# Rewriting the order of work in a nine-unit FP32 layer kernel: first unit by token tile, row statistics earlier and without GpSimd, stores on ScalarE's DMA queue, four buffers for product 4

**Profiler page.** The page is one execution under the profiler, slowest core; times in us unless marked ns, Lnnn a source line. Parts: engine busy times, 40 slices in busy tenths (PEclk is TensorE's granted clock), DMA queues, the critical chain, the costliest instruction groups (busy, mean ns, idle before and its releaser), DMA issues.

```text
span 852.1 us, 8833 instructions
## 1 busy us (share of the span) xinstructions
PE 774.1 (91%) x3462; PEld 602.6 (71%) x3462; DVE 530.1 (62%) x659; ACT 335.6 (39%) x414; POOL 77.2 (9%) x129
## 2 busy tenths in 40 slices
PE   2499887799985998989998999999999999999997
PEld 2376765578753786768887888787777787777873
DVE  4577955757376564789678889857444535453432
ACT  1446735355324444342346335523323240424121
POOL 2010402411304112001000000000000000000000
PEclk9989998999996999999999999999999999999999
DMA  9324244342552434544676564520252324010500
GB/s 361 140 111 161 100 179 128 113 148 112 185 163 73 147 112 162 183 152 148 209 277 227 212 210 173 197 75 20 105 197 74 123 78 161 36 50 1 199 0 2
DMA packets 26969, 117.20 MB, mean 138 GB/s; under 512 B 3392, under 2 KB 3632, under 8 KB 19760
## 3 DMA queue, kind: packets, MB, share of 16 engines
q1 hardware_dynamic: 26928, 116.65, 37.8%
HBM read 95.60 MB, written 37.77 MB: 157 GB/s over the span
## 4 chain that ended last, share of the span: by engine, by line
PE 57%; DVE 14%; DMA 11%; issue 8%; ACT 6%; POOL 3%; SPq 0%; DVEq 0%; ACTq 0%; POOLq 0%
PE main L842 18%; PE main L843 17%; PE main L844 17%; DMA rows<-x 5%; DMA bc<-mv_d 3%; ACT rows L794 2%; DMA wl4f<-wB 1%; POOL mvu L715 1%; DMA wl6f<-wB 1%; POOL nm L716 1%; PE spare L924 1%; PE lgp L924 1%; ACT rows L796 1%; DMA mv_d<-mvs 1%; DVE x0f L983 1%
## 5 line engine op out<-in xcount | busy, mean ns | idle before, releaser
L983 DVE TENSOR_TENSOR s<-s,main 128x512 f32<-128x512 f32 x72 | 48.6, 683 | 78.4 <-PE main L844 78.4
L794 ACT ACTIVATE rows<-rows 128x1024 f32<-128x1024 f32 x24 | 25.3, 1053 | 57.3 <-DMA rows<-x 57.3
L983 DVE TENSOR_TENSOR u<-u,main 128x512 f32<-128x512 f32 x36 | 24.1, 683 | 35.8 <-PE main L844 35.8
L786 ACT ACTIVATE u<-u 128x512 f32<-128x512 f32 x32 | 20.1, 629 | 62.2 <-DVE u L983 62.2
L796 ACT ACTIVATE rows<-rows,nm 128x1024 f32<-128x1024 f32 x24 | 27.6, 1151 | 31.5 <-POOL nm L716 31.5
L786 ACT ACTIVATE s<-s 128x512 f32<-128x512 f32 x32 | 20.0, 629 | 50.9 <-DVE s L983 50.9
L983 DVE TENSOR_TENSOR u<-s,main 128x512 f32<-128x512 f32 x36 | 24.5, 684 | 24.7 <-PE main L844 24.5
L786 ACT ACTIVATE rows<-rows 128x512 f32<-128x512 f32 x16 | 10.1, 632 | 72.6 <-DVE rows L983 72.6
L771 ACT ACTIVATE s<-main 128x512 f32<-128x512 f32 x36 | 20.7, 594 | 40.9 <-PE main L844 23.0
L715 POOL TENSOR_SCALAR mvu<-acs 128x1 f32<-128x1 f32 x24 | 15.0, 627 | 188.0 <-ACT rows L794 188.0
L786 ACT ACTIVATE u<-main 128x512 f32<-128x512 f32 x32 | 19.0, 596 | 32.1 <-PE main L844 32.0
(11 more groups left out here) (673 smaller groups left out, 2451.0 us busy)
## 6 DMA issues: line engine op xcount, KB each, us to landing
out<-x SPq DMA_DIRECT2D x31, 512.0 KB, 6.4
rows<-x SPq DMA_DIRECT2D x26, 512.0 KB, 5.6
H_d<-u SPq DMA_DIRECT2D x32, 256.0 KB, 3.0
H_d<-stage SPq DMA_DIRECT2D x16, 256.0 KB, 3.1
H_d<-s SPq DMA_DIRECT2D x16, 256.0 KB, 3.3
rows<-xh_d SPq DMA_DIRECT2D x16, 256.0 KB, 5.6
x6f<-H_d SPq DMA_DIRECT2D x4, 1024.0 KB, 5.6
w2f<-w2T SPq DMA_DIRECT2D x2, 2048.0 KB, 10.4
```

Of the source, the lines that this page charges most:

```text
L786: ins = eng.activation(dst, src, ACT.Silu)
L794: eng.activation(row_buf(r), row_buf(r), ACT.Copy, accum_out=acs[:, b, 0:1]).then_inc(s_st1, 1)
L983: return eng.tensor_tensor(o, a, b, op)
```

**Timings so far.**

- median of 3 runs: 855.65 us (853.0 to 856.98)
- profiled execution: 853.91 us, span 852.1 us
- TensorE (PE) busy: 774.1 us, 91%
- VectorE (DVE) busy: 530.1 us, 62%
- ScalarE (ACT) busy: 335.6 us, 39%
- GpSimd (POOL) busy: 77.2 us, 9%
- mean granted TensorE clock: 0.968
- DMA: 117.20 MB, mean 138 GB/s

**Task.**

```python
xn = _layernorm(x)
# recurrence branch
g = sigmoid(einsum('btd,ed->bte', u, gate_w) + gate_b); u_g = u * g
aa = tanh(a); d_eff = d + mean(u_g, axis=1) @ d_lr_u @ d_lr_v / rank
s = G * cumsum(b * u_g / G_safe);  y = c * s + d_eff * u_g
# routed branch
route_probs = softmax(xr @ wr.T); routes_k, indices_k = top_k(route_probs, 2)
gates = routes_k / sum(routes_k)
h = silu(xr @ w1.T); h = silu(h @ w3.T); h = h @ w2.T
for k in range(TOP_K):
    out = out.at[indices_k[:, k]].add(gates[:, k:k + 1] * h)
return x + s * silu(out)
```

**Modification.**

- The list of unit 0 is new. The first product (i = 0) is now done in two halves of 256 tokens (`MP`), each as soon as two token tiles are transposed. Token tiles 1, 4, 5, 6 and 7 get their row statistics from ScalarE (`NS`) and not from VectorE's `bn_stats`. Product 2's operand is formed by token tile (`TQ`, `HQ`, `LZ`), and two sums of weights move to GpSimd (`SP`).
- For units 1 to 3 each ROW load is issued two STAT steps ahead of its use, and ScalarE computes the negative mean itself (`squares`) where it waited for GpSimd. GpSimd turns four tiles of sums into mean and deviation at once (`MVC`). The statistics come earlier in the list, and each half of a unit has a broadcast buffer of its own (`bcs`).
- `ST` is issued by ScalarE and not by SyncE.
- Results of product 4 go into one of the nine places (`"o"`, four tiles) and not into `stage` (two tiles), which is gone.
- Only the logits are gathered in units 0 to 3; the choice of experts (`RM`, `RD`, `RB`) is made once for all tokens in unit 4.

```diff
+def lo_place(n, i):
+    return "l2" if n == 0 and i == 2 else LO_PLACE[i]
...
         if n == 0:
-            for t in range(4, 8):
-                at(0, 0, t - 4, "NA", t)
-                at(0, 0, t - 4, "NB", t)
-                at(0, 0, t - 4, "TR", t)
-                at(0, 0, t - 4, "TE", t, 0)
-                at(0, 0, t - 4, "TE", t, 1)
+            at(0, 1, 0, "TR", 6)
+            at(0, 1, 0, "TE", 6, 0)
+            at(0, 1, 0, "TE", 6, 1)
+            at(0, 1, 0, "TQ", 2)
+            at(0, 1, 1, "TR", 7)
+            at(0, 1, 1, "TE", 7, 0)
+            at(0, 1, 1, "TE", 7, 1)
...
+            at(0, 2, 0, "WH", 0, 3)
+            at(0, 2, 0, "WO", 0, 3)
+            at(0, 2, 0, "T", 0, 1)
+            at(0, 2, 0, "T", 0, 3)
+            at(0, 2, 1, "HI", 0, 3)
+            at(0, 2, 1, "T", 0, 4)
...
         else:
-            at(n, -5, 0, "XL", n, "a")
-            at(n, -4, 0, "XL", n, "c")
-            at(n, -2, 0, "XL", n, "b")
+            at(n, -4, 0, "XL", n, "a")
+            at(n, -3, 0, "XL", n, "c")
+            at(n, -2, 2, "XL", n, "b")
             at(n, 0, 0, "XL", n, "d")
+            first = n == 1
+            at(n, *((-1, 0) if first else (-2, 0)), "HI", n, 0)
+            at(n, *((-1, 0) if first else (-2, 2)), "LO", n, 0)
+            at(n, *((-1, 3) if first else (-1, 0)), "HI", n, 1)
+            at(n, *((-1, 3) if first else (-1, 1)), "LO", n, 1)
             if ln:
-                at(n, -2, 0, "LN", n, "a")
-                at(n, -1, 0, "LN", n, "c")
-                at(n, 0, 0, "LN", n, "b")
+                at(n, *((-2, 1) if first else (-4, 3)), "LN", n, "a")
+                at(n, *((-1, 0) if first else (-3, 2)), "LN", n, "c")
+                at(n, *((0, 0) if first else (-1, 3)), "LN", n, "b")
                 at(n, 0, 2, "LN", n, "d")
-                for b in "ac":
-                    at(n, 0, 1, "LQ", n, b)
-                for b in "bd":
-                    at(n, 1, 1, "LQ", n, b)
-            at(n, -2, 2, "HI", n, 0)
-            at(n, -2, 3, "LO", n, 0)
-            at(n, -1, 2, "HI", n, 1)
-            at(n, -1, 3, "LO", n, 1)
-        if n < GATE:
-            at(n, 0 if n else 1, 3, "LE", 2 * n)
-            at(n, 1, 0 if n else 3, "RA", 2 * n)
-            at(n, 2, 1, "RT", 2 * n)
-            at(n, 2, 3, "RB", 2 * n)
...
-        if n + 1 < GATE:
-            when = ((0, 0), (0, 2), (1, 2), (2, 2), (3, 2), (4, 1), (4, 3), (5, 2)) if n else (
-                (2, 0), (2, 2), (3, 0), (3, 2), (4, 0), (4, 2), (5, 1), (5, 3))
-            for t, w in enumerate(when):
-                r = (n + 1) * 8 + t
-                at(n, *w, "ROW", r)
-                at(n, *w, "STAT", r)
-            at(n, 4, 2, "MV", 2 * (n + 1))
-            at(n, 6, 2, "MV", 2 * (n + 1) + 1)
-            at(n, 4, 3, "BC", 2 * (n + 1))
-            at(n + 1, 0, 0, "BC", 2 * (n + 1) + 1)
+                at(n, *((0, 0) if first else (-1, 1)), "LQ", n, "a")
+                at(n, *((0, 0) if first else (-1, 1)), "LQ", n, "c")
+                at(n, 1, 1, "LQ", n, "b")
+                at(n, 1, 1, "LQ", n, "d")
+                c = 2 * n
+                at(n, *((0, 2) if first else (-1, 3)), "LE", c)
+                at(n, *((1, 0) if first else (0, 2)), "RA", c)
+                at(n, 2, 0, "RT", c)
+                at(n, 1, 3, "LE", c + 1)
+                at(n, 2, 0, "RA", c + 1)
+                at(n, 4, 0, "RT", c + 1)
+            at(n, 0, 1, "T", n, 1)
+            at(n, 0, 3, "T", n, 2)
+            at(n, 0, 3, "T", n, 4)
+            at(n, 1, 0, "HI", n, 2)
+            at(n, 1, 1, "LO", n, 2)
+            at(n, 1, 1, "T", n, 3)
...
+        if 0 < n < GATE:
+            if n == 1:
+                when = [(0, i, j) for i, j in ((2, 0), (2, 0), (2, 2), (3, 0), (3, 2), (4, 0), (4, 2), (5, 0))]
+            else:
+                when = [(n - 1, i, j) for i, j in ((-1, 0), (-1, 2), (0, 1), (0, 3), (1, 2), (2, 2), (3, 2), (4, 1))]
+            for t, (m, i, j) in enumerate(when):
+                r = n * 8 + t
+                at(m, i, j, "STAT", r)
+                if r < 8 * GATE - 2:
+                    at(m, i, j, "ROW", r + 2)
+                if t % 4 == 3:
+                    k = 4 * i + j
+                    at(m, *divmod(k + 2, 4), "MVC", 2 * n + t // 4)
+                    at(m, *divmod(k + 5, 4), "MV", 2 * n + t // 4)
+                    at(m, *divmod(k + 5, 4), "BC", 2 * n + t // 4)
 
...
+    for g in range(4):
+        at(GATE, 3 + g, 0, "RM", g)
+    at(GATE, 6, 1, "RD", 0)
+    at(GATE, 6, 3, "RB", 0)
...
-    steps = [("ROW", 0), ("ROW", 1), ("WL", 0, 2, "11"), ("ROW", 2), ("ROW", 3), ("WL", 0, 6, "12"), ("CST", 0),
-             ("ROW", 4), ("ROW", 5), ("ROW", 6), ("ROW", 7), ("WL", 0, 4, "22"), ("WL", 0, 3, "21"),
-             ("NA", 0), ("NA", 1), ("NB", 0), ("TR", 0), ("TE", 0, 0), ("NA", 2), ("NB", 1), ("TR", 1), ("TE", 1, 0),
-             ("NA", 3), ("NB", 2), ("TR", 2), ("TE", 2, 0), ("WH", 0, 0), ("WO", 0, 0), ("NB", 3), ("TR", 3), ("TE", 3, 0),
-             ("TE", 0, 1), ("TE", 1, 1), ("WH", 0, 1), ("WO", 0, 1), ("TE", 2, 1), ("TE", 3, 1)]
+    steps = [("ROW", 0), ("ROW", 1), ("ROW", 2), ("WL", 0, 2, "11"), ("ROW", 3), ("ROW", 4), ("ROW", 5), ("WL", 0, 6, "12"),
+             ("ROW", 6), ("ROW", 7), ("WL", 0, 4, "22"), ("WL", 0, 3, "21"), ("CST", 0),
+             ("NA", 0), ("NS", 1), ("NA", 2), ("NB", 0), ("TR", 0), ("TE", 0, 0), ("TE", 0, 1), ("NB", 1), ("TR", 1), ("WH", 0, 0),
+             ("TE", 1, 0), ("NB", 2), ("TL", 0, 0), ("TE", 1, 1), ("NA", 3), ("WO", 0, 0), ("TL", 1, 0),
+             ("MP", 0, 0), ("NS", 4), ("TR", 2), ("TE", 2, 0), ("TE", 2, 1), ("NB", 3), ("MP", 0, 1), ("TR", 3),
+             ("TE", 3, 0), ("TE", 3, 1), ("NS", 5), ("TL", 2, 0), ("TL", 3, 0), ("MP", 0, 2), ("MP", 0, 3), ("XS", "a"), ("XS", "c"),
+             ("WH", 0, 1), ("NB", 4), ("TL", 0, 1), ("TL", 1, 1), ("NB", 5), ("MP", 1, 0), ("TR", 4), ("TE", 4, 0), ("TE", 4, 1),
+             ("SP", 0, 1), ("SP", 0, 3), ("PO", 0, 0, 0), ("MP", 1, 1), ("PO", 0, 0, 1), ("TL", 2, 1), ("TL", 3, 1), ("WO", 0, 1),
+             ("TR", 5), ("ROW", 8), ("ROW", 9), ("TE", 5, 0), ("TE", 5, 1), ("NS", 6), ("MP", 1, 2), ("PO", 0, 0, 2), ("S", 0, 2), ("NS", 7),
+             ("MP", 1, 3), ("PO", 0, 0, 3), ("WH", 0, 2), ("NB", 6), ("TQ", 0), ("TQ", 1), ("NB", 7), ("WO", 0, 2)]
...
+        elif s[0] == "MM" and s[2:] == (4, 0) and s[1] <= GATE:
+            take(s[1], "o")
...
-        stage = sb("stage", [P, 2, HT])
...
-        bc = sb("bc", [P, 2, HT])
+        bcs = [sb(f"bc{h}", [P, 2, HT]) for h in range(2)]
+        bst = sb("bst", [P, 2, 12])
...
+            return {0: w_f(2, 1), 1: w_f(6, 1), 2: w_f(6, 0)}.get(p, w_f(p, 1)) if w == 0 else w_f(p, 1)
...
-            return stage[:, j % 2, :] if n < L2 else xt[:, j, :]
+            return xf(n, "o")[:, j, :] if n < L2 else xt[:, j, :]
...
+            return (lgp[1], spare) if t % 2 else (main[4], lgp[0])
...
                 elif kind == "BC":
+                    n, h = divmod(s[1], 2)
                     wait(s_mvd, 16 * nth("MV", s[1]))
-                    if nth(*s) > 1:
-                        wait(s_ln, 2 * nth(*s) - 2)
-                    eng.dma_start(bc[:, :, :], mv_d[s[1]].partition_broadcast(P)).then_inc(s_bc, 16)
-                elif kind == "ST":
-                    n, i, j = s[1:]
-                    c_ready(wait, n, i, j)
-                    o, h = OUT_OF[i]
-                    q = s_ss[j] if i == 6 else s_sg[j % 2] if i == 4 else s_su[j]
-                    eng.dma_start(H_d[n, o, h, :, j, :], c_buf(n, i, j)).then_inc(q, 16)
+                    if n > 1:
+                        wait(s_ln, nth("LN", n - 1, "cd"[h]))
+                    eng.dma_start(bcs[h][:, :, :], mv_d[s[1]].partition_broadcast(P)).then_inc(s_bc[h], 16)
...
+                elif kind == "SP":
+                    k = s[2]
+                    for p in (3, 4) if k == 1 else (2,):
+                        wait(s_wl[p], wloads[(0, p)])
+                    if k == 1:
+                        ins = eng.tensor_tensor(w_f(5, 1), w_f(3, 1), w_f(4, 1), ALU.add)
+                    else:
+                        wait(s_sp, 1)
+                        ins = eng.tensor_tensor(w_f(3, 1), w_f(2, 1), w_f(3, 1), ALU.subtract)
+                    ins.then_inc(s_sp, 1)
+                elif kind == "NS":
+                    t = s[1]
+                    wait(s_ns, nth(*s))
+                    total, square = sums(t)
+                    eng.tensor_scalar(mv0[:, t, 0:1], total, 1.0 / D, None, ALU.mult)
+                    link(eng.tensor_scalar(mv0[:, t, 1:2], square, 1.0 / D, EPS, ALU.mult, ALU.add))
+                    eng.tensor_tensor(mv0[:, t, 1:2], mv0[:, t, 1:2], mhalf[:, 0:1], ALU.pow).then_inc(s_rs[t], 1)
+                elif kind == "MVC":
+                    k = nth(*s)
+                    h = s[1] % 2
+                    wait(s_st2, 4 * k)
+                    if k > 2:
+                        wait(s_mvt, k - 2)
```

(160 more changed lines are left out.)

260 lines of the change are left out of this document (143 added, 117 removed).

**Outcome.** Change in run time: -7.2%.

The changed kernel takes 793.6 us (median; 792.81 to 794.77) against 855.69 us for the kernel before. The ratio is 0.9279 (95% interval 0.9254 to 0.9305), a gain of 7.2% or about 62 us. The forecast was 811 us with a range of 790 to 834 us: the time lies in the range, near its fast end. The profiled execution has a span of 792.2 us.

The account below looks back on a forecast made before the run. The prediction took TensorE to bound the kernel, with the whole gain ahead of 507 us: 855.65 - 25 (units 1 to 3) - 10 (unit 0's start) - 10 (rest of unit 0) = 811 us, range 790 to 834 us.

Parts of the forecast that it names:

- TensorE bounds the kernel, and nothing changes behind unit 4: Whole kernel: TensorE is the bound, has almost no idle time after 507 us, and the change leaves that part alone.
- ScalarE's wait for GpSimd's negative mean is the cause in units 1 to 3: Units 1 to 3: ScalarE waits 31.5 us between a row's sum and squares, and evacuations that free PSUM stand behind.
- 25 us from units 1 to 3: Units 1 to 3: two thirds of 37 us lost to idle time and lower clock are won back, 25 us.
- 10 us from a start by pairs of token tiles, whose half products cost little: Start of unit 0: first product starts with two token tiles ready, not four; 10 us counted, 256-column halves cost little.
- 10 us from the rest of unit 0: Unit 0, 43.5 to 147 us: sums by token tile and buffers for product 4 recover about 10 us.
- A few us given back by the expert choice in unit 4: Unit 4: gathering the expert choice there may lose a few us, since VectorE is busy 62.90 of 77 us.
- Places of the statistics in the list: Units 1 to 3: statistics are broadcast earlier, so VectorE's normalisation also stops waiting; no size of its own.
- The way to the other side: Units 0 to 4: operand loads and evacuations wait 10 us in each, nothing won, 870 us; chance of slower 0.03.

**Why the prediction came near: half of the cause, and a sum that was too small.**

**What caused the gain.** The changed kernel takes 793.6 us against 855.69 us, 62 us less, where 811 us were forecast. About 32 of the 62 us come from ScalarE's waits around the row statistics and from the queue of the stores, nearly all in units 1 to 3, and the other 30 or so mostly from the start and the body of unit 0. The first share is shown by runs: with the rows loaded two steps ahead, the negative mean made on ScalarE and the stores issued by ScalarE, and nothing else, the kernel before took 823.8 us (ratio 0.9622); 27.9 us of that lie in units 1 to 3, which take 256.4 us in all against 284.3 us before and 254.5 us in the changed kernel. Without the move of the stores the other two brought 26 us (ratio 0.969). The second share is the difference, and the windows place it without saying which part of the new list brought it: with those three parts alone unit 0 started at 32.06 us and took 112.66 us, in the changed kernel it starts at 18.36 us and takes 99.41 us, 27 us less in all.

**The mechanism in units 1 to 3.** Every engine goes through one list, so a wait of ScalarE for something not urgent delays the urgent step behind it. Before, one row tile made ScalarE wait twice: for its load (57.3 us in the whole kernel) and for GpSimd's mean (31.5 us). The line of the page before for the first of them, and the timelines of ScalarE and then of TensorE before, in unit 2:

```profile
L794 ACT ACTIVATE rows<-rows 128x1024 f32<-128x1024 f32 x24 | 25.3, 1053 | 57.3 <-DMA rows<-x 57.3
```

```profile
256.77 1.06 ACT L794 ACTIVATE rows<-rows 128x1024 f32<-128x1024 f32 x1 [6.92 <-DMA rows<-x]
257.73 0.19 ACT L794 ACTIVATION_READ_ACCUMULATOR rows<-rows 128x1 f32 x1
261.56 1.15 ACT L796 ACTIVATE rows<-rows,nm 128x1024 f32<-128x1024 f32 x1 [3.65 <-POOL nm L716]
262.62 0.19 ACT L796 ACTIVATION_READ_ACCUMULATOR rows<-rows,nm 128x1 f32 x1
262.71 1.06 ACT L771 ACTIVATE s<-main 128x512 f32<-128x512 f32 x2
```

```profile
255.21 0.39 PE L844 MATMUL main<-x0r,wl0r 128*128 128x512 f32 x1
263.34 0.79 PE L842 MATMUL main<-x7r,wh1r 128*128 128x512 f32 x1 [7.75 <-ACT s L771]
263.93 0.63 PE L843 MATMUL main<-x4r,wh1r 128*128 128x512 f32 x1
```

The evacuation (L771) stands behind the two waits of 6.92 and 3.65 us, and TensorE stands for 7.75 us and restarts at the lower clock: the first matmuls last 0.79 and 0.63 us where the last one ahead of the wait lasts 0.39 us. With the mean alone on ScalarE the same wait of TensorE was 4.29 us, and with the rows alone loaded two steps ahead it was gone.

Point by point:

- *TensorE bounds the kernel, and nothing changes behind unit 4.* Right: that part went from 340.5 to 339.8 us.
- *ScalarE's wait for GpSimd's negative mean is the cause in units 1 to 3.* Half of the cause. Put alone into the kernel before, the mean on ScalarE brought 20 us (ratio 0.9771) and the earlier row loads brought 22 us (0.9746), but together 26 us (0.969; each of the three is uncertain by some 4 to 5 us). The traces place the overlap. In unit 2 the two parts all but add up: 7.5 us by the mean, 11.9 us by the rows, 18.6 us by both. At the wait shown above they overlap, but the mean also shortens product 1 of that unit from 19.95 to 14.99 us, which the rows alone do not (20.73 us), and the rows shorten product 6 from 17.1 to 11.6 us, which the mean alone does not (18.1 us). In unit 1 they do not: 6.8 us by the mean, 3.7 us by the rows, 3.5 us by both, and with the rows ahead TensorE's wait for VectorE at product 6 of that unit grows from 3.41 us to 7.40 us (6.53 us with both). So part of what rows ahead win is lost at the next wait behind; why that one grows was not tried. Undone alone in the changed kernel, the mean cost only 3 us (ratio 0.9315 against 0.9279) and the row loads 12 us (0.9424). The prediction chose the 31.5 us and did not weigh the 57.3 us on the same engine; it did count on the earlier loads as well, so the forecast of the sum did not hang on that choice.
- *25 us from units 1 to 3.* The size was near, and a little small: 29.7 us by the windows. It was two thirds of the time above a floor of 82 us a unit, put together from 77.0 us for unit 4 and 5 us for routing. Unit 4 in fact lasted 80.6 us before, since the windows were cut a few us off the unit's edges. The floor came out well all the same, and partly by luck: TensorE is busy 78.0 us in unit 4, and unit 2 now lasts 82.4 us without idle time. What was too small is the share: by the right cuts the three units stood 38.3 us above that floor, and 29.7 us of it were won, nearly four fifths. Nearly all of it can be had without the new places in the list, since rows ahead, mean and store queue alone in the kernel before bring 27.9 us of it. Unit 1 alone still takes 92.9 us, 16 more routing matmuls included.
- *10 us from a start by pairs of token tiles, whose half products cost little.* The size was small (13.7 us) and the reason was wrong. The changed kernel does its first product in two halves of 256 tokens, each as soon as two token tiles are transposed. With these half products held back until four token tiles were ready, the kernel took 789.5 us, 4 to 5 us *less* than the change (ratio 0.9225, interval 0.9204 to 0.9247), though its first product started at 22.5 us: that is still 9.5 us ahead of the kernel before, without any start by pairs. The traces suggest another cause: before, the normalisation of a row tile stood in the list behind the rest (`TE`) of the tile ahead of it, which waits for a transposition and two copies. VectorE's timeline before:

```profile
6.85 0.76 DVE L1025 TENSOR_SCALAR wh6f<-wh6f,stage 128x1024 f32<-128x1024 f32 x1
10.93 0.69 DVE L983 TENSOR_TENSOR x3r<-x0f,x2r 128x512 fp32r<-128x512 f32 x1 [3.32 <-ACT x0f L745]
...
12.98 0.76 DVE L1025 TENSOR_SCALAR wh6f<-wh6f,stage 128x1024 f32<-128x1024 f32 x1
...
16.99 0.69 DVE L983 TENSOR_TENSOR x3r<-x0f,x2r 128x512 fp32r<-128x512 f32 x1 [3.25 <-ACT x0f L745]
```

  That loop gave the first three tiles 6.1 us apart (6.85, 12.98 and 19.04 us). In the new list two tiles are transposed before the first such rest. The new order of these steps, without the half products, is in the run that took 789.5 us; no run put it alone into the kernel before.
- *10 us from the rest of unit 0.* It brought 15.3 us and was the least well argued term. Most of it lies in products 5 and 6: they took 34.6 us before (from 112.08 to 146.72 us) and take 22.3 us now (from 95.47 to 117.77 us). One wait there was TensorE's for the means of the next unit, 5.72 us, which was still 5.24 us with rows ahead, mean and store queue alone. What ended it is therefore none of these three, and undoing the mean or the early rows in the changed kernel leaves the two products at 22.3 and 22.7 us. The early places of the statistics and the four-tile batch on GpSimd are the likely ones of what is left, and were not tried apart, so the cause of this term stays open.
- *A few us given back by the expert choice in unit 4.* It did not happen on TensorE: VectorE's busy time there rose from 66.5 to 73.4 us and the unit took 80.1 us against 80.6 us.
- *Places of the statistics in the list.* The prediction named them beside ScalarE's order. Units 2 and 3 with the places of before, all else as changed, cost 5 us (ratio 0.934). Buffers for product 4 and the second broadcast buffer were not tried alone.
- *The way to the other side: product 4's place and ScalarE's stores make loads and evacuations wait, 870 us.* It did not happen. With the stores on ScalarE's queue the kernel with rows ahead and mean was 5 to 6 us faster by the medians, not slower. The number did not add up either: 10 us in each of five units is 50 us, which gives some 906 us and not 870.

**What to carry to other kernels.**

When every engine follows one list, add up the waits of an engine that is mostly idle and ask what urgent step stands behind each. Judge a part both by a run that has it alone and by one that lacks it alone, and read both by unit: the mean on ScalarE was worth 20 us alone in the old kernel and 3 us in the finished one, and two parts that add up in one unit can overlap in another. Start a pipeline early only if the early work does not stand in the queue ahead of what feeds the next stage. Cut windows at events (the first matmul of a unit) and not at round times, since a few us of error go straight into an estimate of the floor.

**What was not expected of the hardware.**

GpSimd and VectorE delay each other, in both directions, by more than the instruction's own time. In the changed kernel two sums of weights run on GpSimd from 30.3 to 39.8 us. The timeline of GpSimd, then that of VectorE:

```profile
30.31 4.53 POOL L774 TENSOR_TENSOR wl5f<-wl3f,wl4f 128x2048 f32<-128x2048 f32 x1
34.98 4.83 POOL L777 TENSOR_TENSOR wl3f<-wl2f,wl3f 128x2048 f32<-128x2048 f32 x1
```

```profile
26.26 0.81 DVE L1134 TENSOR_SCALAR rows<-rows,mv 128x1024 f32<-128x1024 f32 x1
26.98 1.29 DVE L1091 TENSOR_TENSOR x5r<-x1f,x4r 128x512 fp32r<-128x512 f32 x2
30.38 5.01 DVE L1134 TENSOR_SCALAR rows<-rows,mv 128x1024 f32<-128x1024 f32 x1 [2.11 <-POOL mv L785]
35.31 5.65 DVE L1091 TENSOR_TENSOR x5r<-x1f,x4r 128x512 fp32r<-128x512 f32 x2
40.89 2.28 DVE L1091 TENSOR_TENSOR wl1r<-wl6f,wh1r 128x2048 fp32r<-128x2048 f32 x1
```

The same scaling of a row tile takes 0.81 us alone and 5.01 us beside the first sum, and the two rests take 1.29 us alone and 5.65 us beside the second: 8.6 us more, right ahead of the weight rest `wl1r`, for which TensorE waits before product 1 (2.3 us). In the other direction, GpSimd's step for the negative mean took 0.20 to 0.21 us in most places of the kernel before and 2.35 us while VectorE ran operations on 2048 columns; that is part of why the mean took so long to come. The timeline of GpSimd before, then that of VectorE:

```profile
259.18 2.35 POOL L716 TENSOR_SCALAR nm<-acs 128x1 f32<-128x1 f32 x1
```

```profile
256.86 4.61 DVE L983 TENSOR_TENSOR x1f<-x1f,bc 128x2048 f32<-128x2048 f32 x2
```

The Trainium skill, page "SBUF — State Buffer", section "Who interferes with whom", says that the two engines share one pair of ports, that a VectorE instruction with two SBUF inputs, or one in a two-port mode, competes there with a GpSimd instruction that reads SBUF, and that the later one blocks until the first is through. The rows above agree with that: the scaling ends at 35.39 us, 0.55 us after the first sum, and the two rests at 40.96 us, 1.15 us after the second. Whether the scaling ran in a two-port mode no row shows. What the sums would cost on VectorE instead was not tried.

ScalarE's queue took the 64 stores at no visible price: 62 of the issues last about 0.33 us on the queue and two last 0.53 and 0.72 us, and ScalarE's activations run on meanwhile (an issue at 142.47 us falls within two activations that run from 141.86 to 142.92 us).
